# Norms and root terms taken at edge slots, the node MLP beside the propagation: one change to a graph network kernel

## Chip, cores and metric

One core of one Trainium2 chip runs the whole program. The metric is the device time of one execution in microseconds (us), the median of the runs shown. Engines are named as in the profile: PE (TensorE; PEld its weight loads), DVE (VectorE), ACT (ScalarE), POOL (GpSimd), SP (SyncE).

## What is computed

A graph has 100,000 nodes with 16 numbers each (`x`) and 50,000 edges (`src`, `dst`; `dst` is sorted). Four layers follow each other, each with a norm ahead of it and a sum onto `x` behind it:

```python
edge_index = jnp.stack([src, dst])
h = jnp.maximum(_layernorm(x, axis=-1), 0.0)
x = x + _L0_gnn_ref(h, edge_index, edge_attr_2, L0_gnn_weight)        # 16 matrices weighted by edge, summed at src
h = jnp.maximum(_layernorm(x, axis=-1), 0.0)
x = x + _L1_gnn_ref(h, edge_index, ...)                               # MLP of every node; messages src -> dst go into it
h = jnp.maximum(_layernorm(x, axis=-1), 0.0)
x = x + _L2_gnn_ref(h, edge_index, edge_type_8, ...)                  # two relational layers, 16 -> 32 -> 16, with root terms
h = jnp.maximum(_layernorm(x, axis=-1), 0.0)
x = x + _L3_gnn_ref(h, edge_weight, src, dst)                         # four steps y[src] = sum of weight * y[dst]
```

Layer 1 is `tanh(relu([g, agg] @ post_w1 + post_b1) @ post_w2 + post_b2)` with `g = relu(h @ pre_w1 + pre_b1) @ pre_w2 + pre_b2` and `agg` the sum at `dst` of `relu(g[src] @ conv_w + conv_b)`. A node without an edge that points to it has `agg = 0`. In layer 2 a node without one has only the root terms `relu(h @ root1 + b1) @ root2 + b2`.

## The kernel before, in words

The edges lie in 392 columns of 128 slots (`COLS`, `P`), once in the order of their source (`by_src`) and once in that of their target (`by_dst`). Rows of nodes live in DRAM tables. Everything that goes from a node to an edge or back is an indirect DMA that POOL issues, one for each column, so 392 for a gather or a scatter of all edges; POOL issues them one after the other. Eight columns make a group, seven groups a turn (`GROUP`, `RING`, `BODY`), and a gather may run seven groups ahead of its user. A segment sum is a scan along the columns on DVE (`Scans`, L908), a carry between the partitions (`carry_part`, L1193) and a scatter of the finished rows (`scatter_part`, L1261).

The stages stand one behind the other, with a barrier of all engines between phases (`Phase`, L65):

- Up to 2215 us: set-up, the sort of the edges by source, and layer 0 (`message_part` L958, `scatter_part`, `mend_part` L1239) into the table `agg0`.
- `norm_phase` (L1292, called at L2723): all nodes in 125 partitions, `x += agg0`, norm, table `h1`.
- `node_mlp_phase` (L1627): layer 1 of every node as if it had no edge, 25 chunks of 32 node columns, 200 units of 500 nodes; results to the table `mlp`. POOL fetches the first six chunks of edge rows beside it (L1823, `LEAD`).
- `edge_mlp_phase` (L1893): 14 chunks of 28 edge columns. A chunk has seven units of 512 edges of kind `m` (source rows: hidden layer, message, scan by target) and seven of kind `z` (target rows: hidden layer, own term and `agg` term, result). POOL gathers 28 columns for each kind and scatters the 28 columns of results over the rows of `mlp`. The results have two buffers: `give_back` (DVE, L2131) waits until the scatter of two chunks ago has landed.
- A second `norm_phase` (L2728): `x += mlp`, norm, table `h2`; then `pad_phase` (L1447) loads the weights of layer 2.
- Layer 2 in one phase: `message_part` (L2758) gathers rows of `h2` by target order and makes the first relation; sums, carry, `mend_part`; `second_relation_part` (L1095) gathers the sums and makes the second; `scatter_part` writes both sums, 48 numbers a row, to `agg23`.
- `relation_node_phase` (L2260): root terms, second root terms and norm of all nodes, 25 chunks of 32 columns; table `y0`.
- `propagate_part` (L2520) four times: POOL gathers, DVE multiplies each group by the edge weights (L2563) and runs the scans of the turn before; a carry and a mend lie between two steps. PE and ACT do nothing there. Then the last scatter and `finish_phase` (L2574), `out = x + y4`.

Within a stage each engine runs its instructions in the order in which they are written; semaphores tie the engines. PE, ACT and DVE work one to two units ahead of each other in the MLP stages, as the pipeline of L2034 to L2052 writes out.

Of the kernel before, what the change touches and what calls it, by code (L numbers as in the profile page):

```python
# [37 lines left out]
AHEAD, LEAD = 6, 6  # L38
# [108 lines left out]
def node_dma(eng, out, in_, sem):  # L147

    eng.dma_start(out[0:112], in_[0:112]).then_inc(sem, 16)  # L149
    eng.dma_start(out[112:NODE_PARTS], in_[112:NODE_PARTS]).then_inc(sem, 16)  # L150

# [806 lines left out]
def message_part(st, block, nc, s, name, table, fin, o, wpad, weights, terms, fout, msgs, out_ps, relation=None, keep=None,  # L958
                 next_gather=None, shared=None, ready=None):
# [20 lines left out]
    rows_ps = ph.ps("rows_ps", [P, 512])  # L980
    turned, copied = ph.sem("turned"), ph.sem("copied")
    bank_full, scaled, summed, tick = ph.sem("bank_full"), ph.sem("scaled"), ph.sem("summed"), ph.sem("tick")
    weighed, placed, kept, paced = ph.sem("weighed"), ph.sem("placed"), ph.sem("kept"), ph.sem("paced")
    scans = Scans(ph, nc, o, msgs, fout)
# [5 lines left out]
    def _(pool):  # L990
# [3 lines left out]
        for n, t, g in groups:  # L994
            if t > 0:
# [3 lines left out]
                else:  # L999
                    pool.wait_ge(placed, 2 * (n - RING + 1))  # L1000
# [10 lines left out]
    def _(act):  # L1011
        for n, t, g in groups:
            if next_gather is not None:
                ring.done(act, g, 16 * GROUP * (t + 1))
                wait(act, turned, n - RING + 1)
                nc.scalar.copy(packed[:, g, :].rearrange("p (k f) -> p k f", f=fin), by_edge(g)[:, :, 0:fin]).then_inc(placed, 1)
# [9 lines left out]
    def _(pe):  # L1026
        for n, t, g in groups:
            if next_gather is None:
                ring.done(pe, g, 16 * GROUP * (t + 1))
            else:  # L1030
                pe.wait_ge(placed, 2 * n + 1)
# [15 lines left out]

    @block.vector
    def _(dve):
        for n, t, g in groups:  # L1050
            if g == 0:
# [4 lines left out]
            if last_turn and g == RING - 1:  # L1056
                tail_scans(dve, paced, scans, summed, nb * n, fout)
            for b in range(nb):
# [22 lines left out]
    return scans, dict(placed=(placed, 2 * RING * TURNS), kept=(kept, RING * TURNS))  # L1081
# [13 lines left out]
def second_relation_part(st, block, nc, s, name, table, places, after, o, w, kept_rows, relation, msgs, shared):  # L1095
# [14 lines left out]
    out_ps = shared["out_ps"]  # L1110
    mid_made, mid_ok, tick = ph.sem("mid_made"), ph.sem("mid_ok"), ph.sem("tick")
# [21 lines left out]

    @block.scalar
    def _(act):
        for n, t, g in groups:
# [5 lines left out]
    def _(pe):  # L1142
        pe.wait_ge(*after["kept"])
        for n, t, g in groups:
# [9 lines left out]
            for b in range(nb):  # L1154
# [5 lines left out]
                last.then_inc(bank_full, 1)  # L1160

    @block.vector
    def _(dve):
        for n, t, g in groups:
# [6 lines left out]
            for b in range(nb):  # L1171
# [12 lines left out]
                scans.slot(dve, t, g * nb + b, nb * (RING - 1 if last_turn else RING))  # L1184
        dve.wait_ge(summed, nb * RING * TURNS)
# [1626 lines left out]
```

## Time and profile before

| | us |
|---|---|
| median of 3 runs (8940.16 to 8946.83) | 8945.36 |
| the profiled execution's own time | 8957.65 |
| its span, from the first to the last instruction | 8955.9 |

The span holds 51,923 instructions. POOL is busy 65% of it, PE 41%, DVE 37%, ACT 18%. The page cuts the span into 40 slices of 224 us: PE is near 90% or more in the slices of the two MLP stages, and from 6400 us on every engine but POOL is close to idle, so an engine's share of the whole span says little here and the stages have to be read one by one. PEclk is the granted clock of PE as a share of 2.4 GHz.

### The profile page before, as it was taken

The numbers are of one execution on the slowest core, as the hardware profiler recorded it, in microseconds if no ns is written. First come the engines' busy times: TensorE is split into PE (matmuls) and PEld (weight loads), VectorE is DVE, ScalarE is ACT, GpSimd is POOL, SyncE is SP. The second block draws the span as 40 slices with busy tenths as digits, with TensorE's granted clock in tenths as the row PEclk, the third lists the DMA queues.
The fourth block names the chain that finished last, engine by engine and source line by source line (L and its number), as shares of the span: only waits on it lengthen the run. The fifth ranks groups of instructions, "written<-read, shape, count | busy, mean of one in ns | idle before, by whom it ended". The sixth has DMA issues, their size and how long they took to land. (4 is left out here: it accounts for less than half of the span.)

```text
span 8955.9 us, 51923 instructions
## 1 busy us (share of the span) xinstructions
PE 3683.0 (41%) x13749; PEld 1895.5 (21%) x13749; DVE 3344.5 (37%) x7187; ACT 1597.8 (18%) x3008; POOL 5815.8 (65%) x5956
## 2 busy tenths in 40 slices
PE   4644326300599999989925655301500000000000
PEld 1101114200244444434414445201300000000000
DVE  8967647600644445444557743200401000000000
ACT  5856500000233333222310000000200000000000
POOL 3767767776472037776327767776477777777775
PEclk9755567655799999999967765555755555555555
DMA  6000010000210001000021122101411111111102
GB/s 190 4 11 18 18 32 7 7 7 18 61 21 18 16 16 19 15 15 19 11 64 14 21 19 14 16 20 54 111 13 15 11 13 12 15 10 7 7 7 62
DMA packets 290517, 229.95 MB, mean 26 GB/s; under 512 B 175061, under 2 KB 260473, under 8 KB 285833
## 3 DMA queue, kind: packets, MB, share of 16 engines
q0 software_dynamic: 189360, 55.86, 7.8%
q1 hardware_dynamic: 98080, 156.90, 6.1%
q10 hardware_dynamic: 2780, 13.80, 0.5%
q8 instruction: 117, 1.92, 0.1%
q14 instruction: 180, 1.47, 0.1%
HBM read 112.75 MB, written 113.33 MB: 25 GB/s over the span
## 5 line engine op out<-in xcount | busy, mean ns | idle before, releaser
L2542 POOL DMA_INDIRECT prop_rows<-step,places x1176 | 1114.3, 948 | 365.0 <-issue 357.6
L1622 POOL DMA_INDIRECT msgs<-t_h,tile_src x392 | 398.2, 1016 | 735.1 <-DVE emlp_stack L1478 497.8
L1216 PE MATMUL steps_bank<-ident,msgs 128*16 128x128 f32 x4 | 1.5, 382 | 2010.2 <-DVE msgs L927 2010.2
L1708 PE MATMUL nmlp_mid_ps<-nmlp_hid,w_self 128*128 128x500 f32 x1600 | 704.6, 583 | 0.0
L1951 POOL DMA_INDIRECT t_mlp<-msgs,tile_write x392 | 401.0, 1023 | 297.0 <-DVE msgs L2138 177.3
L2563 DVE TENSOR_TENSOR msgs<-prop_rows,weight 128x128 f32<-128x128 f32 x196 | 57.4, 293 | 1375.6 <-DMA prop_rows<-step,places 1375.6
L1004 POOL DMA_INDIRECT layer_rows<-t_h,b_gather x392 | 376.9, 961 | 256.0 <-POOLq L86 135.1
L758 POOL DMA_INDIRECT sorted_once<-low_a_data,low_a_place x392 | 393.3, 1003 | 229.0 <-issue 118.8
L758 POOL DMA_INDIRECT sorted_src<-high_a_data,high_a_place x392 | 396.8, 1012 | 141.3 <-issue 118.5
L1808 DVE TENSOR_SCALAR nmlp_mid<-nmlp_mid_ps,w_self_b 128x500 f32<-128x500 f32 x400 | 295.3, 738 | 515.6 <-PE nmlp_mid_ps L1708 512.9
L1280 POOL DMA_INDIRECT t_agg<-msgs,a_write_i x392 | 395.9, 1010 | 119.3 <-issue 119.3
L1622 POOL DMA_INDIRECT msgs<-t_h,tile_dst x392 | 392.6, 1002 | 119.5 <-issue 119.5
L2542 POOL DMA_INDIRECT prop_rows<-t_y,a_gather x392 | 374.9, 956 | 145.3 <-issue 119.2
L1004 POOL DMA_INDIRECT msg_rows<-t_h,a_gather x392 | 381.8, 974 | 134.0 <-issue 118.9
L1280 POOL DMA_INDIRECT t_y<-msgs,a_write_i x392 | 380.9, 972 | 119.6 <-issue 119.6
L1280 POOL DMA_INDIRECT t_agg<-msgs,b_write_i x392 | 379.0, 967 | 119.4 <-issue 119.4
L1128 POOL DMA_INDIRECT layer_rows<-sums,places_b x392 | 372.2, 949 | 121.5 <-issue 119.2
L1216 PEld LDWEIGHTS steps_bank<-ident,msgs 128*16 128x16 f32 x4 | 0.4, 88 | 2010.8 <-DVE msgs L927 2010.8
L2005 PE MATMUL emlp_mid_ps<-emlp_hid,w_msg 128*128 128x512 f32 x784 | 365.0, 610 | 49.6 <-DVE emlp_msgs L2106 49.6
L1708 PEld LDWEIGHTS nmlp_mid_ps<-nmlp_hid,w_self 128*128 128x128 f32 x1600 | 304.0, 190 | 304.2 <-issue 277.0
L2005 PE MATMUL emlp_mid_ps<-emlp_hid,w_self 128*128 128x512 f32 x784 | 368.4, 592 | 0.0
L2009 PE MATMUL emlp_mid_ps<-emlp_msgs,w_agg 128*128 128x512 f32 x784 | 368.4, 592 | 0.0
(396 smaller groups left out, 9190.0 us busy)
## 6 DMA issues: line engine op xcount, KB each, us to landing
prop_rows<-step,places POOLq DMA_INDIRECT x1176, 2.7
t_agg<-zero SPq DMA_DIRECT2D x12, 1400.0 KB
nrel_sums<-t_agg SPq DMA_DIRECT2D x25, 672.0 KB
emlp_same<-same_flat SPq DMA_DIRECT2D x14, 896.0 KB
step<-msgs SPq DMA_DIRECT2D x18, 448.0 KB, 2.7
sorted_once<-low_a_data,low_a_place POOLq DMA_INDIRECT x392, 2.1
sorted_src<-high_a_data,high_a_place POOLq DMA_INDIRECT x392, 2.1
msg_rows<-t_h,a_gather POOLq DMA_INDIRECT x392, 2.4
```

The lines of the kernel that those rows point to most:

```text
L758: pool.indirect_dma_start(out=out, out_offset=bass.IndirectOffsetOnAxis(ap=place[:, g, k:k + 1], axis=0), in_=data[:, g, k * REC:(k + 1) * ...
L1004: pool.indirect_dma_start(out=rows[:, g, k * width:(k + 1) * width], out_offset=None, in_=table, in_offset=bass.IndirectOffsetOnAxis(ap=ga ...
L1128: pool.indirect_dma_start(out=sums[:, g, k * fin:(k + 1) * fin], out_offset=None, in_=table, in_offset=bass.IndirectOffsetOnAxis(ap=places ...
L1280: pool.indirect_dma_start(out=table, out_offset=bass.IndirectOffsetOnAxis(ap=o["write_i"][:, c:c + 1], axis=0), in_=msgs[:, c, :], in_offs ...
L1622: pool.indirect_dma_start(out=rows[:, b, e, k * F:(k + 1) * F], out_offset=None, in_=table, in_offset=bass.IndirectOffsetOnAxis(ap=numbers ...
L1708: last = nc.tensor.matmul(mid_ps[:, h, 0:M], w["self"][:, j, h * P:(h + 1) * P], hid[:, u % 2, j, :], start=(j == 0), stop=(j == 1))
L1808: nc.vector.tensor_scalar(mid[:, u % MIDS, h, :], mid_ps[:, h, 0:M], w["self_b"][:, h:h + 1], 0.0, ALU.add, ALU.max).then_inc(mid_ok, 1)
L1951: pool.indirect_dma_start(out=out, out_offset=bass.IndirectOffsetOnAxis(ap=tiles[2][:, c * CHUNK + k:c * CHUNK + k + 1], axis=0), in_=res_ ...
L2005: last = nc.tensor.matmul(mid_ps[:, h, :], w["msg" if kind == "m" else "self"][:, j, h * P:(h + 1) * P], hid[:, u % 2, j, :], start=(j == ...
L2009: last = nc.tensor.matmul(mid_ps[:, h, :], w["agg"][:, j, h * P:(h + 1) * P], msgs[:, j, 512 * n:512 * (n + 1)], start=False, stop=(j == 1))
L2542: pool.indirect_dma_start(out=rows[:, g, k * width:(k + 1) * width], out_offset=None, in_=table, in_offset=bass.IndirectOffsetOnAxis(ap=ga ...
L2563: nc.vector.tensor_tensor(msgs[:, cols, 0:F], row[:, :, 0:F], weight[:, cols].unsqueeze(2).to_broadcast([P, GROUP, F]), ALU.mult).then_inc ...
```

## The change

Node stages go. `norm_phase`, `node_mlp_phase`, `fetch_rows` and `relation_node_phase` are deleted, with the tables `h1`, `mlp`, `agg23`. In their place:

- `add_phase` only sums: `x + agg0`, kept and written to the table `x1` (17 wide).
- The edge MLP gathers rows of `x1` and does the norm at the slots, for `m` and for `z` rows (`RowNorm` `pre`). An `m` unit now also makes the source's own result (as if it had no edge), so both kinds fill the result pipeline: `x2` and its norm (`post`) at every slot. The target's row goes to the table `h2` by scatter and, in slot order, to `slots_h` and `slots_x`; the source's goes in slot order to `slots_else`. Gathers start inside the phase (`LEAD` 3, `AHEAD` 5).
- The first relation of layer 2 gathers `h2` (zeroed beforehand); where a row was not written, the slot's row of `slots_else` is taken (`select`, DVE, ahead of each group).
- The second relation also makes the root terms at every slot from `slots_h` and the sums (`node`, `add_root`); the result goes onto `home`.
- `close_part` replaces the scatter of `agg23` and the node stage: per turn it adds sums, carry and `home`, norms them and scatters 34 wide rows (`h`, place, `x3`, flag) to `y0`.
- `NodeMlp` does `node_mlp_phase` for all nodes beside the first three propagation steps, `NodeRelation` the node part of layer 2 and the choice between both results beside the fourth; DVE's share of both hangs behind each group of the propagation.

The diff, cut to its core:

```diff
-AHEAD, LEAD = 6, 6
+AHEAD, LEAD = 5, 3
...
 # message_part
-                    pool.wait_ge(placed, 2 * (n - RING + 1))
+                    pool.wait_ge(placed, n - RING + 1)
+                    pool.sem_inc(tick, 1)
+                    pool.wait_ge(selected, n - RING + 1)
...
-                nc.scalar.copy(packed[:, g, :].rearrange("p (k f) -> p k f", f=fin), by_edge(g)[:, :, 0:fin]).then_inc(placed, 1)
...
+            nc.vector.scalar_tensor_tensor(out=here, in0=by_edge(g)[:, :, fin].unsqueeze(2).to_broadcast([P, GROUP, fin]), scalar=0.0,
+                                           in1=other, op0=ALU.is_equal, op1=ALU.mult).then_inc(mixed, 1)
+            dve.wait_ge(mixed, n + 1)
+            nc.vector.tensor_tensor(here, here, by_edge(g)[:, :, 0:fin], ALU.add).then_inc(selected, 1)
...
         for n, t, g in groups:
+            if else_table is not None and n + 1 < len(groups) - 1:
+                select(*groups[n + 1])
...
 # second_relation_part, PE, after the 16 matmuls of a group
+            for m in node_steps(n):
+                node(m)
...
+class RowNorm:
...
+    def finish(self, dve, i, cent, out):
+        nc, c = self.nc, self.chain
+        dve.wait_ge(self.rooted, i + 1)
+        c.do(nc.vector.reciprocal(self.inv[:], self.root[:]))
...
+        nc.vector.scalar_tensor_tensor(out=out, in0=cent, scalar=0.0, in1=self.spread(self.inv), op0=ALU.max,
+                                       op1=ALU.mult).then_inc(self.normed, 1)
...
+def add_phase(nc, s, add_table, out_table):
...
+                nc.vector.tensor_tensor(more, by_node(x(i), F), more, ALU.add).then_inc(summed, 1)
...
 # edge_mlp_phase
+            for c in range(LEAD):
+                for kind in KINDS:
+                    fetch(kind, c)
             for c in range(NC):
                 if c + LEAD < NC:
                     for kind in KINDS:
                         fetch(kind, c + LEAD)
                 if c >= 1:
-                    put(c - 1, ALL)
+                    put(c - 1)
+            put(NC - 1)
...
+                for what in (("msg", "self") if kind == "m" else ("self",)):
+                    for h in range(2):
...
+                if kind == "m":
+                    for h in range(2):
+                        take(u, h, msgs[:, h, 512 * q:512 * (q + 1)], "msg_b")
+                    middle(u, 2)
...
+                else:
+                    if c >= 2:
+                        ring.done(dve, PUT + c % 2, ROUND * (c // 2))
+                        dve.wait_ge(kept[c % 2], 32 * (c // 2))
...
+def close_part(st, block, nc, s, name, o, sums, home, carry, made, norm, rows, cent, table):
...
+        dve.wait_ge(*made)
...
+        for t in range(TURNS):
+            x3 = row(t)[:, :, F + 1:WIDE - 1]
+            row_free(dve, t)
+            nc.vector.tensor_tensor(x3, home[:, cols(t), 0:F], sums[:, cols(t), :], ALU.add).then_inc(added, 1)
...
+            norm.centre(dve, x3, cent_by_edge)
+            norm.vary(dve, t)
+            norm.finish(dve, t, cent_by_edge, row(t)[:, :, 0:F])
...
+class NodeMlp:
...
+    CHUNKS, WINDOWS = NODE_COLS // NCHUNK, STEPS - 1
+    UNITS = CHUNKS * NS
+    FREE = RING * TURNS - 3
...
+    def units(self, window, group):
+        done = lambda n: self.UNITS * (window * self.FREE + min(n, self.FREE)) // (self.WINDOWS * self.FREE)
+        return range(done(group), done(group + 1))
...
+class NodeRelation:
...
+    HALF_STEPS = 2 * (CHUNKS + 2)
...
+            nc.vector.scalar_tensor_tensor(out=x, in0=done[:, :, WIDE - 1].unsqueeze(2).to_broadcast([NODE_PARTS, NCHUNK, F]),
+                                           scalar=0.0, in1=x, op0=ALU.is_equal, op1=ALU.mult).then_inc(self.own, 1)
+            dve.wait_ge(self.own, 2 * c + 2)
+            nc.vector.tensor_tensor(x, x, done[:, :, F + 1:WIDE - 1], ALU.add).then_inc(self.combined, 1)
...
 # propagate_part, DVE, behind the multiply and the scans of a group
             scans.slot(dve, t, g, RING - 1 if last_turn else RING)
+            aside.dve_group(dve, window, n)
...
 # graph_kernel
-            norm_phase(nc, s, "norm1", tables["agg0"], tables["h1"], s["place"])
-            node_mlp_phase(nc, s, w, tables["h1"], tables["mlp"], tiles, edge_rows)
-            edge_mlp_phase(nc, s, w, tables["h1"], tiles, same_flat, tables["mlp"], edge_rows, edge_results)
+            add_phase(nc, s, tables["agg0"], tables["x1"])
+            edge_mlp_phase(nc, s, w, tables["x1"], tiles, same_flat, tables["h2"], slots_h, slots_x, slots_else, edge_rows, edge_results)
...
-            norm_phase(nc, s, "norm2", tables["mlp"], tables["h2"], sb("place_b", [P, NODE_COLS], fp32, part))
...
-                    scatter_part(st, block, nc, s, "write23", by_dst, [scans2, scans3], msgs, tables["agg23"])
-                    mend_part(st, block, nc, s, "mend23", [(made2, 1), (made3, 1)], by_dst["end_key"], carry[:], tables["agg23"], NODES - 1)
-            relation_node_phase(nc, s, w, tables["h2"], tables["agg23"], tables["y0"])
+                close_part(st, block, nc, s, "write3", by_dst, second, home, carry[:, F2:F2 + F], (made3, 1), norm, rows, cent, tables["y0"])
```

## Rows read from the trace of the kernel before

**Rows 1.** Busy time of each engine by stage; (x) counts instructions, PEclk is the clock.

```profile
core 0: us, PE busy (x) PEld busy (x) DVE busy (x) ACT busy (x) POOL busy (x), PEclk, DMA share, GB/s
2215.00:2333.00 118.00, 0.00 (x0) 0.00 (x0) 91.19 (x105) 14.58 (x16) 0.00 (x0) 0.50 0.38 112
2333.00:3257.00 924.00, 910.51 (x3700) 418.10 (x3700) 400.17 (x552) 360.60 (x626) 334.19 (x336) 0.99 0.09 18
3257.00:4559.00 1302.00, 1215.19 (x3980) 549.18 (x3980) 617.73 (x758) 352.86 (x603) 857.67 (x840) 0.96 0.08 16
4559.00:4669.00 110.00, 0.00 (x0) 0.00 (x0) 92.01 (x112) 15.86 (x17) 0.00 (x0) 0.50 0.40 124
...
4693.00:5218.00 525.00, 306.50 (x835) 226.95 (x835) 386.18 (x668) 40.98 (x196) 378.53 (x393) 0.73 0.17 19
5218.00:5710.00 492.00, 275.39 (x1152) 249.74 (x1152) 186.89 (x300) 22.80 (x48) 372.46 (x393) 0.58 0.22 14
...
6208.00:6400.00 192.00, 147.88 (x800) 94.71 (x800) 125.16 (x251) 78.11 (x150) 42.24 (x51) 0.89 0.60 172
6400.00:8400.00 2000.00, 1.99 (x6) 0.80 (x6) 170.60 (x752) 0.00 (x0) 1493.96 (x1571) 0.50 0.16 11
...
8906.00:8956.00 50.00, 0.00 (x0) 0.00 (x0) 14.12 (x5) 0.00 (x0) 0.00 (x0) 0.50 0.90 256
```

**Rows 2.** POOL's groups by line: line, operation, count | busy us, mean ns | idle before.

```profile
L2542 POOL DMA_INDIRECT prop_rows<-step,places x1176 | 1114.3, 948 | 365.0 <-issue 357.6 <-DMA step<-steps_carry,a_end_place 7.3
L1951 POOL DMA_INDIRECT t_mlp<-msgs,tile_write x392 | 401.0, 1023 | 297.0 <-DVE msgs L2138 177.3 <-issue 119.7
```

**Rows 3.** Timeline of SP in the edge MLP, one load a chunk: start, us, engine, line.

```profile
3406.10 0.32 SPq L1941 DMA_DIRECT2D emlp_same<-same_flat  x1
...
3491.81 0.32 SPq L1941 DMA_DIRECT2D emlp_same<-same_flat  x1
...
4039.66 0.32 SPq L1941 DMA_DIRECT2D emlp_same<-same_flat  x1
...
4149.33 0.32 SPq L1941 DMA_DIRECT2D emlp_same<-same_flat  x1
```

**Rows 4.** Waits of DVE in the edge MLP: total us, times, longest us.

```profile
DVE msgs L2137 <- DMA t_mlp<-msgs,tile_write: 49.8, 3, 22.6
```

**Rows 5.** Timeline of PE: first transposes of two z units, then results of four units.

```profile
3667.37 0.39 PE L1982 MATMUL emlp_rows_ps<-ident,emlp_stack 128*128 128x128 bf16 x4
...
3674.89 0.39 PE L1982 MATMUL emlp_rows_ps<-ident,emlp_stack 128*128 128x128 bf16 x4
...
3682.51 1.92 PE L2022 MATMUL emlp_res_ps<-emlp_mid,w_post_w 128*32 128x512 f32 x16
```

**Rows 6.** Timeline of DVE and POOL in layer 0's scatter.

```profile
1746.88 3.23 DVE L2240 SCALAR_TENSOR_TENSOR basis<-count_in_last,count_carry,basis 128x392 f32<-128x392 f32 x4
1747.35 1.27 POOL L1280 DMA_INDIRECT t_agg<-msgs,a_write_i  x1 [0.30 <-issue]
...
1750.15 3.42 DVE L2243 TENSOR_TENSOR basis<-basis 128x3136 f32<-128x3136 f32 x1
1750.49 3.93 POOL L1280 DMA_INDIRECT t_agg<-msgs,a_write_i  x1 [0.30 <-issue]
...
1754.73 0.97 POOL L1280 DMA_INDIRECT t_agg<-msgs,a_write_i  x1 [0.30 <-issue]
```

**Rows 7.** POOL's busy time beside the node MLP and in one propagation step.

```profile
2333.00:2770.00 437.00, 334.19 (x336) 0.98 0.13 23
...
6906.00:7400.00 494.00, 370.48 (x392) 0.50 0.18 13
```

**Rows 8.** DVE's groups in the node stage of layer 2 (norm of 32 node columns).

```profile
L2479 DVE SCALAR_TENSOR_TENSOR nrel_cent<-nrel_mean,x_nodes 125x512 f32<-125x512 f32 x25 | 20.7, 830 | 0.9
L2503 DVE SCALAR_TENSOR_TENSOR nrel_h<-nrel_cent,nrel_inv 125x512 f32<-125x512 f32 x25 | 17.3, 692 | 1.1 <-DVE nrel_inv L2499 0.2
```

**Rows 9.** Timeline where layer 2's scatter starts, and its last carry on DVE.

```profile
5709.71 0.99 POOL L1280 DMA_INDIRECT t_agg<-msgs,b_write_i  x1 [0.30 <-issue]
...
5723.85 0.17 DVE L1211 COPY layer_carry<-layer_bank 128x16 f32<-128x16 f32 x1 [0.38 <-PE layer_bank L1218]
```

More of the change, by code:

```diff
@@ L983, in message_part @@
     weighed, placed, kept, paced = ph.sem("weighed"), ph.sem("placed"), ph.sem("kept"), ph.sem("paced")
+    if else_table is not None:
+        others = ph.sb("others", [P, 2, BODY * fin])
+        others_in, mixed, selected = [ph.sem(f"others_in{b}") for b in range(2)], ph.sem("mixed"), ph.sem("selected")
     scans = Scans(ph, nc, o, msgs, fout)
@@ L1160, in _, with add_root @@
                 last.then_inc(bank_full, 1)
+            for m in node_steps(n):
+                node(m)
     @block.vector
     def _(dve):
+        def add_root(n):
+            if n == 0:
+                dve.wait_ge(home_in, 16)
+            dve.wait_ge(root_back, n + 1)
+            x = home[:, n * GROUP:(n + 1) * GROUP, 0:F]
+            nc.vector.tensor_tensor(x, x, by_node(back_ps), ALU.add).then_inc(root_added, 1)
+        for sem, count in freed:
+            dve.wait_ge(sem, count)
         for n, t, g in groups:
@@ L1901, in edge_mlp_phase @@
+WIDE = 2 * (F + 1)
+def edge_mlp_phase(nc, s, w, table, tiles, same_flat, out, slots_h, slots_x, slots_else, rows, results):
     E, G, Q = CHUNK * P, CG, CS
@@ L1935, in piece, with by_column, row, result @@
             return q if kind == "m" else slot(q)
+        def by_column(ap, width):
+            return ap.rearrange("p (k f) -> p k f", f=width)
+        def row(kind, c):
+            return by_column(rows[:, c % AHEAD, KINDS[kind], :], F + 1)
+        def result(c):
+            return by_column(results[:, c % 2, :], WIDE)
+        def post_rows(kind, c):
+            return by_column(other[:], F) if kind == "m" else result(c)[:, :, F + 1:2 * F + 1]
         @block.sync
         def _(sp):
-            for c in range(NC):
+            def load_same(c):
@@ L1943, in _, with put @@
+            load_same(0)
+            for c in range(NC):
+                if c > 0:
+                    keep("z", c - 1)
+                if c + 1 < NC:
+                    load_same(c + 1)
+                keep("m", c)
+            keep("z", NC - 1)
+            sp.wait_ge(stored, 16 * NC)
+            for b in range(2):
+                sp.wait_ge(kept[b], 32 * ((NC + 1 - b) // 2))
         @block.gpsimd
         def _(pool):
-            def put(n, pieces):
-                b, c = n % 2, min(n, NC - 1)
-                pool.wait_ge(back_ok, n + 1)
+            def put(c):
+                pool.wait_ge(post.normed, 2 * c + 2)
@@ L2329, in _ @@
[L2329 to L2350 removed]
+            W = NCHUNK * WIDE
@@ L2352, in _ @@
+            for c in range(self.CHUNKS):
+                wait(sp, self.combined, c - 1)
+                node_dma(sp, self.done_rows[:, c % 2, :], self.table[:, c * W:(c + 1) * W], self.landed[c % 2])
         @block.tensor
         def _(pe):
-            def turn_rows(t, k):
-                c = R5 * t + k
-                pe.wait_ge(packed, c + 1)
-                wait(pe, rows_ok, c)
+            pe.wait_ge(self.late.back_ok, self.CHUNKS)
+            pe.wait_ge(*resume)
+            for c in range(self.CHUNKS):
+                pe.wait_ge(self.norm.normed, c + 1)
@@ L2568, in _ @@
             scans.scan(dve, TURNS, f)
+    aside.beside(block, window, range(len(groups)), resume)
     ring.end_phase(range(RING), 16 * GROUP * TURNS)
```

1337 lines of the change are left out of this document (713 added, 624 removed).

## The prediction, blind

> **What bounds the kernel now.** I read the span by stage first: each engine's busy time in the stretches between two phases [rows 1]. The bound changes from stage to stage. The node MLP is PE's (910.5 of 924 us at clock 0.99), the edge MLP mostly PE's (1215 of 1302). The two norm stages (118 and 110 us) run on nothing but DVE, ACT and transfers. From 4693 us on POOL's indirect DMAs decide: 392 of them fill each relation stage, each scatter and each propagation step, and while PE is close to idle for the 2000 us of the propagation, POOL is busy for 1494. The node stage of layer 2 (192 us) stands between two POOL stages and uses little of POOL. So about 1344 us (118 + 924 + 110 + 192) are stages of all nodes in which POOL, the bound of everything behind them, does little or only runs ahead.
>
> POOL's groups [rows 2] give the prices: a gather of a step takes 0.948 us; a scatter in the edge MLP takes 1.023, and with 0.305 us of issue gap (119.7/392) 1.328 us, 37.2 us for the 28 of a chunk and kind.
>
> The loads that SP makes once a chunk show the edge MLP's pace [rows 3]: 85.7 us a chunk early, 109.7 late. Late, DVE waits for the scatter of two chunks ago before it hands results over [rows 4]: POOL's 84 descriptors at 1.328 are 111.6 us, so once the prefetched gathers are used up POOL sets the pace. This is the bound that the new stage will meet from the start.
>
> **The change part by part.**
>
> *Norm 1, node MLP and edge MLP, 2344 us before.* `add_phase` reads `agg0` and writes `x1`, 17 numbers a row, 6.8 MB each way. The finish stage moves 12.8 MB in 50 us [rows 1], so 13.6 MB take 53, plus some 12 for start and barrier: 65 (55 to 90).
>
> The new edge MLP has 14 chunks as before. On PE an `m` unit becomes as long as a `z` unit, 7.52 us [rows 5]; 14 units and two rounds of results (16 of 28 matmuls take 1.92 us; about 4 with the transposes) make 14 x 7.52 + 2 x 4 = 113.3 us a chunk. POOL has the same 84 descriptors, 111.6 us, and with four norms' contention (about 2.9, priced below) 114.4. PE and POOL are nearly level. I take 116, with 2.5 for units that wait behind a norm in DVE's queue. DVE itself is not the bound: 618/14 = 44 us a chunk becomes about 70 (14 more evacuations of 0.75, four norms of about 3.4). The start is 53 us (28 gathers at 1.328, then about 16 for a norm, the split and the first layer). The gathers that ran beside the node MLP, 334 us on POOL [rows 7], are now inside: 6 batches of 37.2; most fits the pace, and I add 20 for early waits (0 to 60). The tail is 51 (12 for results and norm, 37.2 for the last scatter, 2 to land). Together 53 + 20 + 14 x 116 + 51 = 1748, between 1691 (pace 113.3, no early waits) and 1860 (pace 124). Sum: 65 + 1748 - 2344 = **-531**.
>
> *Norm 2* goes: **-110**. Its cover is nothing; it was alone.
>
> *First relation.* DVE is busy 386 us for 49 groups, 7.9 a group, and two operations of `select` (about 0.6 together for 128 elements) still fit the 10.1 us that POOL takes for eight gathers. `select` of group n+1 stands ahead of group n's work, so DVE's end comes one group later: **+10** (0 to 20, and 35 if POOL's new wait on `selected` empties the ring).
>
> *Second relation.* PE is at 275 of 492, 5.6 us a group of 10.0; the root terms add about 3.5. **0** (0 to 15); the cover is POOL's gathers, and without it the terms cost 49 x 3.5 = 172.
>
> *`close_part`.* The scatter used to start at 5709.71, right behind the last gather, while the last carry came at 5724.0 [rows 9]. Now the first row needs that carry (14.3 us) and the norm of a turn, eight operations of some 1.2 to 1.5 us (a norm's operations take 0.69 to 0.83 for 512 columns [rows 8], a turn has 896): 11.5. That is +26. Then DVE norms the next turns beside POOL. What a DVE operation with two inputs costs POOL stands in layer 0's scatter [rows 6]: four of 0.81 us stretch a descriptor from 0.97 to 1.27 us (0.30/0.81 = 0.37 us per us), while a single one of 3.42 us holds a descriptor for 3.93 (2.96/3.42 = 0.87). The 41 us of such operations here cost between 0 and 36; I take 25. **+51** (26 to 67).
>
> The Trainium skill ("SBUF — State Buffer", section "Who interferes with whom") says that a DVE instruction with two SBUF inputs contends with a GpSimd instruction that reads SBUF, not with one that only writes it, and infers that a `tensor_tensor` leaves descriptor generation alone. The descriptor of 3.93 us speaks against that here; by it this term would be 26 and the next one nearly 0, which is a rival below.
>
> *Node stage of layer 2* goes, a phase boundary of about 10 stays: **-182**.
>
> *Propagation, 2000 us.* The node MLP's 200 units (4.55 us each on PE, 910.5/200) lie in three windows of 46 of the 49 groups: 3 x 46/49 x 500 = 1408 us, 7.0 us a unit, 1.45 units a group of 10.2 us. PE has the room at its high level. DVE had 171 us of work in 2000 and gets 400 and the norms: about 4.5 us a group more, room for that too, and POOL runs seven groups ahead. What is left is contention. Beside the node MLP a descriptor took 334.19/336 = 0.995 us, in a step 370.48/392 = 0.945 [rows 7]: 16.8 us for the 94.6 units of that stretch, so 36 for 200. Norms: 25 x (0.83 + 0.69 + 0.69) = 54 us x 0.37 = 20. The relation's node work in step four: about 55 us of two-input work and 25 x 2 x 0.69 for the choice, 90 x 0.37 = 33. **+90** (0 to 240; the top is 0.87 for all of it and waits of POOL for late groups).
>
> **Sum.** -531 - 110 + 10 + 0 + 51 - 182 + 90 = -672. The profiled execution took 8957.65 us (span 8955.9), so 8286; it lies 12 above the median of 8945.36, which leaves **8273**. All low ends together give about 8080, all high ones about 8590; they will not fall together, so the forecast's own range is 8160 to 8400.
>
> **Rivals.**
>
> *POOL and the results' buffers pace the edge MLP.* Late in the stage of before this was so [rows 3, 4]; with DVE bursts of norms between `back` and the handover, and `kept` as a second condition, the two buffers may cost 122 to 125 us a chunk. For it: PE's 113 and POOL's 114 are level, so any hiccup adds. Against: `put` stands behind two batches of gathers, as before. 14 x 8 = 107 more: 8380.
>
> *Two-input operations cost POOL nothing.* Against it stands the descriptor of 3.93 us; for it, that only 0.05 us a descriptor showed beside the node MLP. 25 + 53 less, or so: 8195.
>
> *The fourth step does not hold the relation's node work* (the change then doesn't do there what it says): it has 49 groups for work that took 192 us with PE at 148 and a chain of ACT and DVE. If it trails behind the last gather: +187, 8460. Against: 500 us of room.
>
> *PE's clock falls in the propagation.* At 56% busy the second relation had 0.58 of the clock, the node stage at 77% 0.89, the first relation at 58% 0.73 [rows 1]. In the propagation PE would be 65% busy in short pieces. At the low level (1.2 GHz) a unit takes 9.1 us, 200 of them 1821 against 1408 of room: +413, 8686. By a middle clock of 0.78 the units just fit, so I count this only for a clock near 0.5.
>
> The Trainium skill ("TensorE: Matmul & The Clock Gate", Part 1) calls the throttled level the default, which activity lifts; the stretches with PE idle stand at 0.50 here, in agreement. By it the propagation begins at the low level, and the time is that of this rival if the short pieces don't lift it.
>
> *Other side: slower.* DVE's queue is in order. `aside` stands behind each group's multiply, so a unit that waits for PE or ACT holds the next multiply, and POOL's ring of seven groups runs dry. From a pace of about 10.4 us a unit the steps grow to what the units take. If the node MLP gets no cover at all its 910 us come back: 9183. It decides from 672/910 = 74% uncovered. For it: each unit is a chain PE, ACT, PE, DVE. Against: it is pipelined as the node MLP of before, at 4.55 us.
>
> **How the numbers follow.** The forecast has 0.58, two inputs at no cost 0.12, the paced edge MLP 0.12, the low clock 0.08, the fourth step 0.06, no cover 0.04. The likeliest gives 8273. The range takes the first three cases and most of the forecast's bounds: 8140 to 8430; the low clock, the fourth step and no cover are left out with 0.18. A measurement here tells 0.2%, 18 us. Every case but the last is faster by more: 0.95; same 0.01; slower 0.04.
>
> **What would show it.** Right: SP's loads in the edge MLP 116 us apart, PE busy over 95% there; the first `close_part` scatter about 26 us behind the last gather; propagation steps of about 515 to 530 us with POOL's mean near 0.99 us and no wait of POOL for DVE beyond a few us; PE's clock there over 0.75. Wrong: loads at 122 or more with DVE waiting for landed scatters; a clock of 0.5 with PE full; POOL waiting on `used` in every group; a stretch between the last gather of step four and the last scatter. What would break the forecast as a whole is a step of over 700 us.

## The result and the profile after

The changed kernel takes 8299.34 us (median of 4 runs, 8290.26 to 8303.7) against 8942.76 before: ratio 0.9279, interval 0.9263 to 0.9295. The prediction was 8273, the range 8140 to 8430. The profiled execution took 8301.86 us; its span is 8300.1, 655.8 less than before, where the sum of the parts was 672.

Stage by stage, busy time of each engine in the changed kernel; the rows answer to [rows 1].

```profile
core 0: us, PE busy (x) PEld busy (x) DVE busy (x) ACT busy (x) POOL busy (x), PEclk, DMA share, GB/s
2215.00:2269.00 54.00, 0.00 (x0) 0.00 (x0) 14.60 (x8) 12.20 (x8) 0.00 (x0) 0.50 0.76 252
2269.00:4093.00 1824.00, 1636.21 (x5125) 717.96 (x5208) 950.60 (x1444) 479.74 (x784) 1195.84 (x1176) 0.96 0.18 19
...
3274.82:3397.25 122.43, 116.18 (x368) 50.98 (x373) 67.74 (x104) 34.24 (x56) 94.39 (x93) 0.99 0.19 20
...
4116.60:4657.00 540.40, 327.18 (x835) 210.62 (x835) 412.94 (x766) 31.18 (x147) 379.94 (x393) 0.71 0.16 31
4657.00:5148.00 491.00, 329.69 (x1838) 280.19 (x1838) 196.69 (x348) 77.06 (x195) 371.03 (x392) 0.75 0.30 33
...
5173.30:5696.80 523.50, 0.00 (x0) 0.00 (x0) 51.37 (x66) 9.24 (x17) 393.00 (x392) 0.50 0.06 13
5696.80:6211.10 514.30, 356.42 (x1237) 155.48 (x1238) 208.39 (x490) 152.45 (x249) 385.49 (x393) 0.83 0.14 20
6211.10:6724.00 512.90, 367.51 (x1242) 157.71 (x1241) 200.10 (x436) 148.29 (x241) 384.54 (x393) 0.84 0.18 13
...
7238.00:7740.00 502.00, 195.82 (x400) 77.48 (x400) 173.82 (x435) 80.68 (x126) 381.23 (x392) 0.50 0.24 32
```

The time was saved where it was expected: two norm stages and two node stages are gone, and PE now works 356 of the 514 us of a propagation step. Two terms differ most from the sum, in opposite directions: the edge MLP took 1824 us where 1748 was forecast, and the propagation 2043 (5696.8 to 7740.1) where 2090 was.

The edge MLP's pace, from SP's load of each chunk, beside [rows 3]: 122.4 us, and from 2537.10 to 3888.62 eleven chunks at 122.9.

```profile
3274.82 0.33 SPq L1902 DMA_DIRECT2D emlp_same<-same_flat  x1
3397.25 0.33 SPq L1902 DMA_DIRECT2D emlp_same<-same_flat  x1
```

PE is busy 116.2 of these 122.4 us. Its largest wait inside that stage (total us, times, longest):

```profile
PE emlp_mid_ps L1996 <- DVE emlp_msgs L2120: 77.3, 41, 3.3
```

L2120 is the evacuation of `mid_ps`, which has two banks. The timeline of PE and then of DVE around the longest wait of one chunk:

```profile
3346.20 3.60 PE L1996 MATMUL emlp_mid_ps<-emlp_hid,w_msg 128*128 128x512 f32 x8
3352.27 5.40 PE L1996 MATMUL emlp_mid_ps<-emlp_hid,w_self 128*128 128x512 f32 x8 [2.47 <-DVE emlp_msgs L2120]
...
3363.55 3.60 PE L1996 MATMUL emlp_mid_ps<-emlp_hid,w_self 128*128 128x512 f32 x8
```

```profile
3346.41 2.45 DVE L2139 TENSOR_TENSOR_SCAN emlp_msgs<-emlp_same,emlp_msgs 128x512 f32<-128x512 bf16 x2
3348.78 0.84 DVE L1489 CAST emlp_stack<-emlp_normed_m 128x1344 bf16<-128x1344 f32 x1
...
3349.63 0.61 DVE L2162 TENSOR_TENSOR msgs<-msgs,emlp_back_ps 128x448 f32<-128x448 f32 x1
...
3350.93 0.62 DVE L1723 SCALAR_TENSOR_TENSOR msgs<-emlp_post_mean,msgs 128x448 f32<-128x448 f32 x1
3351.47 1.40 DVE L2120 TENSOR_SCALAR emlp_msgs<-emlp_mid_ps,w_msg_b 128x512 f32<-128x512 f32 x2
```

Both banks are full while DVE goes through two scans, a copy, a handover and the start of a norm; only then come the two evacuations. PE stands for 2.47 us, and its next eight matmuls take 5.40 us instead of 3.60: the granted clock of that stretch (3352.27 to 3357.67) was 0.68, so part of it ran at 1.2 GHz, against 1.00 (2.4 GHz) behind it. This chunk has three such waits, of 1.33, 2.47 and 2.13 us. The clock does not fall behind each of them: behind the 2.13 us the eight matmuls took 3.70 us, and in another chunk so did those behind 2.51:

```profile
2738.74 3.70 PE L1996 MATMUL emlp_mid_ps<-emlp_hid,w_self 128*128 128x512 f32 x8 [2.51 <-DVE emlp_msgs L2120]
```

Of the twenty waits of 2.1 to 2.5 us in the ten chunks from 2661 to 3889, twelve were followed by 5.2 to 5.4 us and eight by 3.70; the two chunks with two falls are 124.1 and 124.2 us long, the others 122.3 to 122.5.

`close_part`'s first scatter came 25.80 us behind the last gather (POOL's timeline; its 11.34 us ahead of the propagation is a phase boundary):

```profile
5173.26 1.05 POOL L2361 DMA_INDIRECT t_y<-kept,b_write_i  x1 [25.80 <-DVE kept L1750]
...
5696.81 0.98 POOL L2740 DMA_INDIRECT prop_rows<-t_y,a_gather  x1 [11.34 <-POOLq L115]
```

POOL's group in the later propagation steps (before: 948 ns in [rows 2]); no wait for DVE's groups stands in it:

```profile
L2740 POOL DMA_INDIRECT prop_rows<-step,places x1176 | 1147.6, 976 | 365.7 <-issue 357.5 <-DMA step<-steps_carry,a_end_place 8.2
```

### The profile page after: what moved, and what is told of

Read it like the earlier page. It is cut to its first block and busy times, and to the rows that moved or that the text cites. A ratio compares the mean times of both kernels' runs of the same rounds, so it can differ in the third digit from the quotient of the medians.

```text
span 8300.1 us, 56302 instructions
## 1 busy us (share of the span) xinstructions
PE 4392.9 (53%) x15180; PEld 2106.7 (25%) x15263; DVE 3682.4 (44%) x8115; ACT 1847.8 (22%) x3355; POOL 5831.5 (70%) x5905
## 5 line engine op out<-in xcount | busy, mean ns | idle before, releaser
L2436 PE MATMUL steps_mid_ps<-late_hid,w_self 128*128 128x500 f32 x1600 | 848.3, 681 | 239.6 <-DVE late_mid L2549 237.8
L1996 PE MATMUL emlp_mid_ps<-emlp_hid,w_self 128*128 128x512 f32 x1568 | 753.2, 614 | 77.3 <-DVE emlp_msgs L2120 77.3
L1934 POOL DMA_INDIRECT t_h<-msgs,tile_write x392 | 407.2, 1039 | 386.2 <-DVE msgs L1750 198.9
L2120 DVE TENSOR_SCALAR emlp_mid<-emlp_mid_ps,w_self_b 128x512 f32<-128x512 f32 x392 | 294.3, 751 | 645.0 <-PE emlp_mid_ps L2000 409.0
L1945 POOL DMA_INDIRECT msgs<-t_x,tile_src x392 | 395.3, 1008 | 174.8 <-issue 119.2
L2436 PEld LDWEIGHTS steps_mid_ps<-late_hid,w_self 128*128 128x128 f32 x1600 | 350.9, 224 | 653.3 <-issue 600.9
L2361 POOL DMA_INDIRECT t_y<-kept,b_write_i x392 | 393.0, 1003 | 145.0 <-issue 119.2
L1945 POOL DMA_INDIRECT msgs<-t_x,tile_dst x392 | 393.3, 1003 | 119.5 <-issue 119.5
L1176 POOL DMA_INDIRECT layer_rows<-sums,places_b x392 | 371.0, 947 | 128.4 <-issue 118.6
L1996 PEld LDWEIGHTS emlp_mid_ps<-emlp_hid,w_self 128*128 128x128 f32 x1568 | 304.3, 196 | 452.0 <-issue 325.7
L2549 DVE TENSOR_SCALAR late_mid<-steps_mid_ps,w_self_b 128x500 f32<-128x500 f32 x400 | 283.2, 729 | 278.8 <-PE steps_mid_ps L2436 278.7
```

What stands on the lines that cost most here:

```text
L1176: pool.indirect_dma_start(out=sums[:, g, k * fin:(k + 1) * fin], out_offset=None, in_=table, in_offset=bass.IndirectOffsetOnAxis(ap=places ...
L1934: pool.indirect_dma_start(out=out, out_offset=bass.IndirectOffsetOnAxis(ap=tiles[2][:, c * CHUNK + k:c * CHUNK + k + 1], axis=0), in_=resu ...
L1945: pool.indirect_dma_start(out=rows[:, b, e, k * (F + 1):(k + 1) * (F + 1)], out_offset=None, in_=table, in_offset=bass.IndirectOffsetOnAxi ...
L1996: last = nc.tensor.matmul(mid_ps[:, i % 2, :], w[what][:, j, h * P:(h + 1) * P], hid[:, u % 2, j, :], start=(j == 0), stop=(kind == "m" an ...
L2120: nc.vector.tensor_scalar(out_ap, mid_ps[:, i % 2, :], w[bias][:, h % 2:h % 2 + 1], 0.0, ALU.add, ALU.max).then_inc(mid_ok, 1)
L2361: pool.indirect_dma_start(out=table, out_offset=bass.IndirectOffsetOnAxis(ap=o["write_i"][:, c:c + 1], axis=0), in_=row(t)[:, g * GROUP + ...
```

## The experiments

Two questions stood open: what sets 122.4 us a chunk (the prediction had a rival that gave 122 to 125, with POOL and the result buffers as its cause), and what of the 43 us in the propagation is contention, by which operations. All but the last kernel had one run each; the stages of their profiled executions are compared with those above. The kernel before, run beside them, had medians of 8950.2 to 8957.5 us, 7 to 15 more than in the result, so a difference of some 10 us between two spans says little.

**Nothing beside the propagation** (`e1_no_beside`).

```diff
-            aside.dve_group(dve, window, n)
...
-    aside.beside(block, window, range(len(groups)), resume)
```

> Leaves out the node MLP and the relation's node part, with all their instructions on PE, ACT, DVE and SP, so x is only partly summed at the nodes; gathers, multiplies, scans and carries of the propagation stay. In the changed kernel the four steps take 503, 503, 503 and 501 us from first to last gather and POOL's descriptors there a mean of 0.976 us; in the kernel before 494 to 500 us and 0.948. Theory: what remains of the cost of the work beside the propagation is contention of DVE with POOL's descriptors, so the steps fall to 494 to 497 us, the mean to 0.948 to 0.956, and the span by 30 to 45 us. Rival: the +43 us of the four steps came from something else (34 wide rows, stores, the larger table), then the steps stay at 500 to 503 and the span falls by less than 10 us.

The first two steps, first to last gather:

```profile
core 0: us, PE busy (x) PEld busy (x) DVE busy (x) ACT busy (x) POOL busy (x), PEclk, DMA share, GB/s
5696.00:6190.00 494.00, 0.00 (x0) 0.00 (x0) 43.30 (x208) 0.00 (x0) 374.36 (x392) 0.50 0.12 20
6201.00:6694.00 493.00, 0.00 (x0) 0.00 (x0) 39.06 (x161) 0.00 (x0) 371.88 (x392) 0.50 0.18 13
```

The span fell by 41.8 us to 8258.3. The node MLP, 910 us of PE in a stage of its own, and the node part of layer 2 together cost 42 us beside POOL, and the growth is in POOL's busy time: 371.9 against 382.9 us in the second step (6211 to 6714). By step it is 9.3, 11.1 and 11.3 us where the node MLP lies and 9.6 in the fourth.

**The edge MLP scatters nothing** (`e2_no_put`).

```diff
 def put(c):
...
-                for k in range(CHUNK):
-                    pool.indirect_dma_start(out=out, ..., in_=results[:, c % 2, k * WIDE + F + 1:(k + 1) * WIDE], ...)
...
 # give_back
-                        ring.done(dve, PUT + c % 2, ROUND * (c // 2))
...
```

> The edge MLP scatters nothing: 28 of POOL's 84 descriptors a chunk, the wait for their landing and the last scatter are gone, so the targets' rows never reach the table h2 and layer 2 takes every row from the slots' own results. Theory: PE with its waits for DVE sets the pace, so SP's loads stay 122 us apart (120.5 to 123), and the stage ends only about 37 to 40 us earlier by its tail. Rival: POOL and the two result buffers pace the stage; then the loads come 113 to 117 us apart and the stage is over 100 us shorter.

```profile
2902.40 0.33 SPq L1902 DMA_DIRECT2D emlp_same<-same_flat  x1
3024.80 0.33 SPq L1902 DMA_DIRECT2D emlp_same<-same_flat  x1
```

```profile
PE emlp_mid_ps L1990 <- DVE emlp_msgs L2114: 77.0, 41, 3.3
```

The loads stay 122.4 us apart with a third of POOL's descriptors gone, and PE's waits for the evacuation stay at 77.0 us. POOL and the result buffers are not the cause. The edit leaves the wait for the stores to `slots_h` and `slots_x` (`kept`), but in the changed kernel's chunks from 2600 to 3900 us DVE waits for no DMA at all, only for PE. Layer 2 began 29.8 us earlier (4086.9 for 4116.7) where 37 to 40 had been expected. (The span grew to 8460.2 by a later stage; see the last section.)

**The two scans apart** (`e3_scan_split`).

```diff
 # an m unit: takes of the message, then
+                    if q >= LAG:
+                        scan(c, q - LAG, 0)
                     middle(u, 2)
                     if q >= LAG:
-                        scan(c, q - LAG)
+                        scan(c, q - LAG, 1)
... # the same in a z unit, ahead of and behind its two takes
```

> The two scans of a piece no longer stand together behind a unit's four evacuations; the first stands between the message's and the own result's evacuations. All work stays. Theory: PE waits 77 us in the stage because DVE comes late with an evacuation when two scans (2.45 us) and a piece of a norm stand together; with bursts 1.2 us shorter the wait falls to 20 to 50 us, the loads come 117 to 120.5 us apart and the span is 25 to 75 us shorter. Rival: POOL sets the pace; then the loads stay 122 us apart and the span is the same within 10 us.

SP's loads, then PE's wait:

```profile
3237.63 0.33 SPq L1902 DMA_DIRECT2D emlp_same<-same_flat  x1
...
3354.80 0.33 SPq L1902 DMA_DIRECT2D emlp_same<-same_flat  x1
```

```profile
PE emlp_mid_ps L1996 <- DVE emlp_msgs L2120: 36.9, 35, 7.1
```

117.2 us a chunk, the wait halved, 8235.1 us in its run. Nothing changed but the order of DVE's instructions, so the pace was set by when DVE comes to the evacuations. Of the 5.3 us a chunk, 3.6 are waits (0.15, 1.30 and 0.92 us are left of 1.33, 2.47 and 2.13) and 1.7 the clock, which fell behind none of them.

**Which of DVE's operations hold POOL** (`e4_dve_probe`): batches on scratch tiles beside the last scatter, where DVE had nothing to do.

```diff
                 scatter_part(st, block, nc, s, "write4", by_src, [scans], msgs, tables["y4"])
+                    for _ in range(80):
+                        do(v.tensor_scalar(b, psum, 0.5, 0.0, ALU.mult, ALU.max))
+                    for _ in range(80):
+                        do(v.scalar_tensor_tensor(out=b, in0=a, scalar=0.5, in1=a, op0=ALU.mult, op1=ALU.mult))
...
```

> Beside the last scatter, where DVE was idle, DVE runs six batches on scratch tiles, each instruction waiting for the one before: 80 tensor_scalar from PSUM, 80 scalar_tensor_tensor with two SBUF inputs, 80 tensor_reduce, 80 tensor_tensor with two SBUF inputs, 80 copies f32 to bf16, 40 scans. The last scatter took 499 us with a mean of 0.969 us a descriptor. Theory of the prediction: an operation with two SBUF inputs costs POOL 0.37 us or more per us of DVE, so descriptors beside the second, fourth and last batch have a mean of 1.2 to 1.6 us, and those beside tensor_scalar from PSUM and tensor_reduce stay at 0.97. Rival (the Trainium skill, SBUF - State Buffer, section Who interferes with whom): two SBUF inputs contend with reads alone, so descriptors beside these stay at 0.97 and only the copies, if they take the shared ports, stretch them.

POOL's timeline beside scalar_tensor_tensor (two rows), tensor_reduce, copies and scans:

```profile
7805.32 1.12 POOL L1399 DMA_INDIRECT t_y<-msgs,a_write_i  x1 [0.30 <-issue]
7806.74 1.12 POOL L1399 DMA_INDIRECT t_y<-msgs,a_write_i  x1 [0.30 <-issue]
...
7862.23 0.97 POOL L1399 DMA_INDIRECT t_y<-msgs,a_write_i  x1 [0.31 <-issue]
...
7976.96 1.23 POOL L1399 DMA_INDIRECT t_y<-msgs,a_write_i  x1 [0.30 <-issue]
...
8020.26 0.97 POOL L1399 DMA_INDIRECT t_y<-msgs,a_write_i  x1 [0.30 <-issue]
```

Over the descriptors that lie wholly in a batch the means are 0.968 us (evacuation from PSUM), 1.122, 0.969 (reduction), 1.122, 1.098 (copies to bf16) and 0.975 (scans, though both inputs are in SBUF). So evacuations, reductions and scans cost nothing; two SBUF inputs and copies do, but less than the 1.2 to 1.6 us expected. The span grew by 15.1 us for some 300 us of DVE.

**Four lengths** (`e9_probe_lengths`): the same with tensor_tensor at four lengths.

```diff
+                    for count, width, copies in ((200, 64, 1), (100, 250, 1), (60, 500, 2), (45, 420, 3)):
+                        for _ in range(count):
+                            one = probe_in[:, 0:width].unsqueeze(1).to_broadcast([P, copies, width])
+                            do(v.tensor_tensor(probe_out[:, 0:width * copies].rearrange("p (c n) -> p c n", c=copies), one, one, ALU.mult))
...
```

> As e4, with other batches beside the last scatter: tensor_tensor with both inputs in SBUF at 64, 250, 1000 and 1260 elements, then 80 with one of the inputs in PSUM (500 elements), then 120 copies f32 to f32. In e4 two-input operations of 0.68 us, 0.713 us from start to start, made POOL's descriptors 1.425 us apart instead of 1.27, twice DVE's pitch. Theory A: at one moment a descriptor needs the port and waits for the end of the operation in progress, so beside back-to-back operations the descriptors' pitch is the next whole multiple of DVE's pitch: about 1.27 to 1.4 us at 64 elements, 1.3 to 1.65 at 250, and equal to DVE's pitch at 1000 and 1260 elements (about 1.35 and 1.7 us). Theory B: a fixed share of DVE's busy time is lost, 0.11 us per us as in e4; then the pitch is 1.40 to 1.43 us in all four batches. Both: one input in PSUM costs nothing (1.27); the copies cost 0.1 to 0.2 us a descriptor.

DVE's groups by shape (mean ns of one, then idle us), and POOL's timeline beside the 250-element batch, the 1260-element batch and the copies:

```profile
L3018 DVE TENSOR_TENSOR steps_probe_out<-steps_probe_in 128x1000 f32<-128x1000 f32 x60 | 74.3, 1239 | 2.0
L3018 DVE TENSOR_TENSOR steps_probe_out<-steps_probe_in 128x1260 f32<-128x1260 f32 x45 | 66.2, 1471 | 1.5
...
L3018 DVE TENSOR_TENSOR steps_probe_out<-steps_probe_in 128x250 f32<-128x250 f32 x100 | 42.0, 420 | 3.4
```

```profile
7816.38 1.06 POOL L1399 DMA_INDIRECT t_y<-msgs,a_write_i  x1 [0.30 <-issue]
7817.75 1.06 POOL L1399 DMA_INDIRECT t_y<-msgs,a_write_i  x1 [0.31 <-issue]
...
7942.41 1.20 POOL L1399 DMA_INDIRECT t_y<-msgs,a_write_i  x1 [0.31 <-issue]
7943.91 1.20 POOL L1399 DMA_INDIRECT t_y<-msgs,a_write_i  x1 [0.30 <-issue]
...
8062.96 1.23 POOL L1399 DMA_INDIRECT t_y<-msgs,a_write_i  x1 [0.30 <-issue]
```

From start to start, DVE's pitch and POOL's mean pitch are 0.260 and 1.296 us (64 elements), 0.454 and 1.357 (250), 1.276 and 1.277 (1000), 1.504 and 1.505 (1260): always a whole multiple, five, three, one and one, and two in e4 (0.713 and 1.425). The first six descriptors beside the 64 elements and the first two beside the 250 still took 0.97 us. The f32 copies fit too, with three of 0.51 to a pitch of 1.53; the copies to bf16 in e4 do so only in part, with 1.22 us for some descriptors, 0.97 and 1.04 for others, and a mean pitch of 1.41. The pitches are those of theory A, by which each descriptor has a moment at which it waits for the end of DVE's operation in progress; that a port is what it waits for is argued. A fixed share of DVE's time is ruled out, since the 1000 elements cost nothing at all. With one input in PSUM the pitch stayed 1.277.

**The copies on ACT** (`e7_act_casts`), in the node MLP beside the first three steps. A normed row enters the first layer as three bf16 parts: it is copied to bf16, the copy subtracted, and the rest copied again; this is the split.

```diff
-            if q == 3:
-                start_split(c + 1)
-                self.splits.step()
-            if q == 4 or q == 5:
-                self.splits.step()
-                self.splits.step()
+            if q == 4:
+                self.subtract(dve, c + 1, 0)
+            if q == 5:
+                self.subtract(dve, c + 1, 1)
...
+        if u % NS in (4, 5, 6) and u // NS + 1 < self.CHUNKS:
+            self.cast(act, u // NS + 1, u % NS - 4)
```

> The three f32 to bf16 copies of each of the node MLP's chunks beside the propagation run on ACT instead of DVE (24 of 25 chunks); all work stays. Theory from the probe (copies stretched POOL's descriptors by up to 0.26 us, evacuations from PSUM and reductions not at all): DVE's work beside POOL costs 43 us over four steps, and about 23 of them come from these copies, so POOL's mean in the first three steps falls from 0.978 to 0.957 to 0.966 and the span is 15 to 28 us shorter. Rival: the cost comes from the evacuations, as the prediction took it (36 of its 90 us); then mean and span stay within 6 us.

The first two steps, first to last gather (503 us each before the edit):

```profile
5698.80:6196.00 497.20, 342.00 (x1222) 149.85 (x1222) 184.53 (x444) 180.11 (x268) 377.28 (x392) 0.86 0.16 21
6206.50:6706.00 499.50, 351.42 (x1232) 151.89 (x1230) 174.63 (x392) 180.71 (x264) 377.81 (x392) 0.86 0.18 13
```

The propagation lost 15.6 us (2043.3 to 2027.7, first gather to last scatter's start), though its fourth step, which the edit does not touch, was 3 longer. POOL's mean in the first three steps is 0.959 to 0.964 us, as expected, and the gain in the propagation is at the low end of the 15 to 28 named; the span of 8288.5 is 11.6 shorter, below it. The copies carry a good third of the 43 us, not the 23 that were worked out from the probe. That the rest comes from operations on two SBUF inputs is argued from the probe; no run took these away.

**All units beside the first step** (`e5_one_window`).

```diff
-    CHUNKS, WINDOWS = NODE_COLS // NCHUNK, STEPS - 1
+    CHUNKS, WINDOWS = NODE_COLS // NCHUNK, 1
...
```

> All 200 units of the node MLP lie beside the first propagation step instead of three; nothing is left out. 4.35 units a group then ask 20 us of PE in the 10.2 us of a group's gathers. Theory (the prediction's rival of a pace over 10.4 us, tried from the other side): the node MLP runs at its own pace of 4.55 to 4.65 us a unit and POOL waits for groups, so the first step takes 925 to 960 us instead of 514, and the second and third fall to 494 to 498 with a POOL mean near 0.948: about +390 us in the span. If the order in DVE's queue (a group's multiply behind whole units) makes a unit dearer than in a stage of its own, the first step takes over 1050 us. If POOL's ring hid the units beyond the room, it would stay below 800.

The first two steps, then POOL's wait:

```profile
5693.00:6720.00 1027.00, 940.75 (x3702) 425.39 (x3702) 528.41 (x981) 440.63 (x722) 384.42 (x392) 0.96 0.08 10
6724.00:7220.00 496.00, 0.67 (x2) 0.27 (x2) 42.43 (x181) 0.00 (x0) 369.90 (x392) 0.50 0.18 13
```

```profile
POOL prop_rows L2740 <- DVE msgs L2761: 424.2, 39, 17.6
```

The step takes 1027 us, more than my 925 to 960 and less than 1050; POOL waits 424 of them for `used`, and the span is 8790.6, 490 longer where 390 was expected. PE was busy 940.75 and waited about 52 for the split of the next chunk (607.8 us by the waits, less the 555.9 ahead of the step). A unit costs 5.1 us beside the gathers, so three windows have room for 200 (1408 us for some 1020). The rival on the other side is real: with 4.35 units a group POOL waits for groups, with 1.45 it does not.

**The load of `slots_x` behind the carry's row** (`e6_home_late`).

```diff
+        sp.wait_ge(*mended)
         sp.dma_start(home.rearrange("p j f -> p (j f)"), ...).then_inc(home_in, 16)
-        sp.wait_ge(*mended)
```

> The load of the slots' rows x2 (3.4 MB, slots_x) is issued behind the landing of the carry's row in the sums instead of ahead of it. Theory: in the changed kernel the first gather of the second relation waits 9.2 us behind POOL's write of the carry (before: 2.3 us) because that load fills the DMA queues; moved behind, the wait is 2 to 4 us and the span 5 to 8 us shorter. Rival: the wait belongs to the write itself; then it stays at 8 to 10 us.

The first gather of the second relation, in the changed kernel and with the edit:

```profile
4657.26 0.99 POOL L1176 DMA_INDIRECT layer_rows<-sums,places_b  x1 [9.20 <-DMA sums<-layer_carry,b_end_place]
```

```profile
4652.59 0.99 POOL L1176 DMA_INDIRECT layer_rows<-sums,places_b  x1 [2.38 <-DMA sums<-layer_carry,b_end_place]
```

The wait is back at the 2.3 us of before. The span did not show it (8302.7): the propagation of this run was 2.9 us longer and the part ahead of the gather 2.2. Seven microseconds are less than one run can tell.

**All of it together** (`e8_all`): e3, e6 and e7, and

```diff
 # pre_slots, m rows
-            ..., [at("m", c - 1, q) for q in range(3, 7)] + [at("z", c - 1, 0)]
+            ..., [at("m", c - 1, 4), at("m", c - 1, 6)] + [at("z", c - 1, q) for q in range(3)]
```

> The split scans of e3, the late load of e6 and the copies on ACT of e7 together, and in the edge MLP the steps that split the next chunk's m rows move from four units in a row to units without a norm's piece. All work stays. Theory: the gains add, 65 + 7 + 20, and the edge MLP's pitch falls from 117.2 to 114.5 to 116.5 us (10 to 35 more), so 8170 to 8215 us against 8299. If the edge MLP meets POOL's 84 descriptors at 1.33 to 1.37 us (112 to 115 us a chunk), the pitch stays above 115.

```profile
2993.78 0.33 SPq L1902 DMA_DIRECT2D emlp_same<-same_flat  x1
3109.42 0.33 SPq L1902 DMA_DIRECT2D emlp_same<-same_flat  x1
```

```profile
2993.78:3109.42 115.64, 114.49 (x367) 50.42 (x372) 67.68 (x104) 34.12 (x57) 89.72 (x86) 1.00 0.22 21
```

8195.55 us, median of 5 runs (8192.97 to 8199.7), ratio to the kernel before 0.9153 (0.9141 to 0.9166): faster than that kernel, and 103.8 us, 1.3%, below the changed one's median; the runs of the two do not overlap. The pitch is 115.64 with PE busy 114.49 of it, and PE's waits for the evacuation fell to 18.4 us in the stage. POOL has no gap there either: it issues 86 descriptors in this chunk, which needs 84, so the two engines are as level as the prediction put them.

## Why the prediction was right, and where its terms were off

- **`add_phase`**: 54 us for 65.
- **Edge MLP**, the step that missed by most: +76. PE's sum of 113.3 was right within 1.2 (PE is busy 114.5 us of e8's 115.6); the "2.5 for units that wait behind a norm in DVE's queue" was the mis-sized term. In the chunk shown it was 5.9 us of waits and 1.8 for matmuls at a lower clock behind one of them. Eleven chunks at 122.9 give 14 x 122.9 = 1720 for 1624; start, early waits and tail were 104 for 124. The mistake was to compare DVE's 70 us with 116: what counts is the longest run of its instructions between two evacuations, against two banks that PE fills in 3.4 us. The rival named the pace (122 to 125), but not the cause: e2 took POOL's scatters and the waits for them away and the pace stayed. That its number came out is luck.
- **Norm 2, node stage**: gone as said; the boundary that stays is 11.3 us for 10.
- **First relation**: 540.4 us to the first gather of the next, against 525 [rows 1]. POOL's write of the carry's row starts 32.28 us behind the last gather instead of 23.11 (before, then after):

```profile
5214.07 1.63 POOL L1252 DMA_INDIRECT sums<-layer_carry,b_end_place  x1 [23.11 <-DMA sums<-msgs]
```

```profile
4646.11 1.95 POOL L1370 DMA_INDIRECT sums<-layer_carry,b_end_place  x1 [32.28 <-DVE layer_carry L1329]
```

These +9.2 are the +10 of the prediction, but the reason it gave is only part of the cause. DVE ends the turn's 34 scans 14.4 us behind the last gather instead of 8.6, and the last group's `select`, which is the one that is not made ahead, stands behind these scans (4628.12); then DVE waits 3.16 us for PE. Another 6.9 is the `slots_x` load, which the prediction did not see: a DMA that the change adds ahead of a wait that POOL stands on.

- **Second relation**: 491 for 492, no cost, as said.
- **`close_part`**: the start 25.8 us late for 26, by the two parts that the prediction named: the carry ends 14.5 us behind the last gather (14.3), the first turn's sums and norm take 11.3 more (11.5). Contention was 14.1 (512.2 us from first to last scatter against 498.1) for the 25 taken.
- **Propagation**: +43 for +90, 511 us a step where 515 to 530 was named. That the node MLP hides there, that no group is late and that the clock holds (0.83 to 0.84 in the first three steps) were right. In the fourth step the clock was 0.50, below the 0.75 named, at no cost: PE had 196 us of work in 502. The price of contention was twice too high: by POOL's busy time against e1 the units and norms cost 32 us for 56, the relation's node work 9.6 for 33. The 36 us for the units were read off POOL's gathers beside the old node MLP [rows 7], which read another table than a step's; what in them was contention was not measured, and e4 and e9 show evacuations to be free. And the ratios of 0.37 and 0.87 from [rows 6] are no rate per us of DVE: by e9 a descriptor waits once, for the end of one operation, so the cost follows the operation's length and the moment at which it falls.
- **Last part**: the boundary ahead of the finish stage grew from 1.8 to 10.7 us (from the last carry's write to the first load). SP waits there 8.4 us at L115, the block in which `recycle` clears spent semaphores; the kernel before has no such wait at this place. POOL's 11.34 us ahead of the propagation end at the same line.
- The two-input rival (POOL loses nothing, 8195) falls: beside `tensor_tensor` with two SBUF inputs a descriptor took 1.122 us against 0.968. The Trainium skill ("SBUF — State Buffer", section "Who interferes with whom") infers that a `tensor_tensor` spares descriptor generation; here it did not, and the measurement decides. Copies stretched descriptors to 1.23 us. There the Trainium skill agrees: it says that copies can enter modes that take the shared ports.
- Three slips in the working, on which the forecast does not rest. The steps grow from a pace of 7.0 us a unit (1408/200), not from 10.4, at which the whole gain would be gone; e5's 5.1 lies below both. The units just fit at a clock of 0.65 (4.55/7.0), not 0.78. And the top of `close_part` is 26 + 36 = 62, not 67.

## What to carry to other kernels

A stage of all nodes that does not use the bottleneck's engine can lie beside one that is bound by it, at the price of contention alone, as long as its pace fits the room: 42 us here for the node work, of which the node MLP alone took 924 in a stage of its own, but 490 more where all units lay beside one step. When an engine with an in-order queue empties another's buffers, look at its longest run of instructions between two evacuations, not at its busy share; putting one scan between the evacuations was worth 65 us. Beside descriptors that POOL makes, prefer evacuations from PSUM, reductions and scans on DVE, give copies to ACT, and keep operations with two SBUF inputs short.

## What the runs showed of the hardware

- POOL's descriptors fall into step with back-to-back operations of DVE with two SBUF inputs, or f32 copies, at a whole multiple of their pitch (1.296, 1.357, 1.425, 1.505 us, and 1.53 for the copies); where that multiple is POOL's own 1.27, nothing is lost.
- After a wait of 2.47 us PE's granted clock was 0.68 over the next eight matmuls, 5.40 us instead of 3.60. Twelve of twenty waits of 2.1 to 2.5 us were followed by such a fall and eight were not; after waits of 0.15 to 1.3 us in e3 the eight matmuls always took 3.70.
- A 3.4 MB load in flight held the landing of one small indirect write for 6.8 us (9.20 to 2.38).
- In e2 no target row reaches `h2`, so every place read from it is zero and all gathers of the second relation read one row of the sums. They took 640.8 us at a DMA share of 0.91, against 491.1 at 0.30 in the changed kernel, with POOL as busy (371.5 and 371.0). In the changed kernel a source without an incoming edge, as 65% of the edges have by the reference's inputs, reads that row too. That the gathers are slow because all read one row is argued, not tried by itself.
